# A fused attention and feed-forward kernel: bias product, column-sum copy, key turn, small steps and TensorE order moved

### What is the reference?

```python
def reference(x, wq, bq, wu, bu, gamma, beta, fc1_q, fc1_scales, fc1_bias, fc2_q, fc2_scales, fc2_bias):
    xn = layernorm(x)                                  # x: (2, 2048, 256)
    # attention: 16 heads of 16 values, one projection for q, k and v
    q = einsum('bse,oe->bso', xn, wq) + bq
    qh = q.reshape(16, b, s, 16)                       # kh = vh = qh
    attn = softmax(einsum('hbqd,hbkd->hbqk', qh, qh) / 16)
    out = einsum('hbqk,hbkd->hbqd', attn, qh).reshape(b, s, 256)
    s = einsum('bse,oe->bso', out, wu) + bu
    # feed-forward with 128-grouped integer weights
    h = layernorm(xn) * gamma + beta
    y = silu(h @ dequant(fc1_q, fc1_scales) + fc1_bias)   # 256 -> 1024
    z = y @ dequant(fc2_q, fc2_scales) + fc2_bias         # 1024 -> 256
    return x + s * silu(xn + 0.5 * z)
```

### Which lines change?

The bias product (`bq_ps`) moves ahead of the turn of group 0's rows, inside the first warm-up, which goes from 7 and 3 products to 5 and 1. ACT's copy of the negative column sums of wq (`minus_w_sum`) moves behind its copy of the first queries, and its PSUM place moves to another bank; PE's second score half now waits for it. The turn of keys 1 to 3 of group 0 moves behind the first score half. The three `centre` steps leave the generator of small steps, and the counts of steps drawn at each place are now given by unit. PE_ORDER is a new string with the same numbers of S, P and X. Nothing that is computed changes.

```diff
@@ -33,8 +33,8 @@
 K_ROWS = 4 * HD
 COPIES = P // K_ROWS
 LATER = GROUPS - 1
-WARM = (7, 3, 8, 3)
-REST_STEPS = (20, {2: 1, 3: 4}, 4)
+WARM = (5, 1, 8, 3)
+REST_STEPS = {"opening": 6, "first rows": 6, ("keys", 1): 4, ("raw", 2): 3, ("raw", 3): 3, ("keys", 2): 4}
 RING = 6
 SCORE_SLOTS = 3
 CHUNKS = GROUPS * CH
@@ -53,10 +53,10 @@
 
 
 PE_ORDER = (
-    "SSSSSPXSSSPXSSXPXSSPSSXPSSPSXPXSSSXPPSXSPSSSPXSSXPSSXSPXSSPXPSSSXP"
-    "SPSSSPSXPSSPXSSPSSXSSPSPSSXPSSXPSSXPXSSSPXSPSSXPSSXPXSSSXPSSXP"
-    "SPSSPXSSPSSXPXSSSPXSSPSSXPSSPSSXPSSPPSSSPXSSPXSSPSSXPXSSSXP"
-    "SSPPSSXSPSXSSPPSSSXPSSPSSXPSSXSPSSPXSSPSSXPSSXPSSPPP"
+    "SSSSSPXPXSSXSSXPSSXSPSSPPSSSXPXSSPXSSSPXSSPPSXSSSXPSSXPXSSXPPSSSXSP"
+    "SPSSPSSXSPXSSPPSSXSSPPSSSXPXSSSPXPSXSSPSSXSPSXPSSXPXSSSXPXSSP"
+    "PSSPSSXPSSXSSPPSSXSSPXSSPSSPPSSSXPSXSSPSPSSXSPSSXPSSPSSXP"
+    "SSPSSPPXSSSXPXSSSPPSSXSSPPSSXPSSSXPXSSSXPSSXPSSXPSSPPP"
 )
 
 
@@ -355,7 +355,7 @@
         key_bank, first_key_ps = [acc_ps[1]] * GROUPS, bank[2][:, 0:P]
         raw_ps = [bank[0][:, 0:EMB], acc_ps[0][:, 0:EMB], acc_ps[1][:, 0:EMB], acc_ps[1][:, 0:EMB]]
         x0_ps = bank[5][:, 0:EH * P]
-        w_sum_ps, bq_ps, top0_ps = bank[1][:, 0:EMB], bank[3][:, EMB:2 * EMB], bank[3][:, 0:P]
+        w_sum_ps, bq_ps, top0_ps = bank[2][:, P:P + EMB], bank[3][:, EMB:2 * EMB], bank[3][:, 0:P]
         FIRST_KEYS, REST_KEYS = slice(0, 4), slice(4, CH)
 
         def spread_keys(part, which):
@@ -520,14 +520,12 @@
             act.dma_start(bq_sb[:, :], bq_row).then_inc(bq_loaded, 16)
             act.wait_ge(ones_ready, 1)
             act.activation(warm_exp[:, :], ones[:, 0:1], ACT.Exp)
+            act.wait_ge(bq_in_psum, 1)
+            act.activation(bq_by_place.rearrange("p (c h d) -> p c h d", h=EH, d=HD),
+                           bq_ps.rearrange("p (h d c) -> p c h d", h=EH, d=HD), ACT.Copy).then_inc(bq_saved, 1)
             act.wait_ge(x0_turned, 1)
             act.activation(x0_T[:, :, :], x0_ps.rearrange("p (h n) -> p h n", h=EH), ACT.Copy).then_inc(x0_T_ready, 1)
             act.dma_start(xT[:, 1:GROUPS, :, :].rearrange("p g h n -> p g (h n)"), x_cols[:, 1:GROUPS, :]).then_inc(x_cols_loaded, 16)
-            act.wait_ge(bq_in_psum, 1)
-            act.activation(bq_by_place.rearrange("p (c h d) -> p c h d", h=EH, d=HD),
-                           bq_ps.rearrange("p (h d c) -> p c h d", h=EH, d=HD), ACT.Copy).then_inc(bq_saved, 1)
-            act.wait_ge(w_sum_in_psum, 1)
-            act.activation(minus_w_sum, w_sum_ps, ACT.Copy).then_inc(w_sum_saved, 1)
             act.wait_ge(q0_hi_ready, 1)
             act.activation(spread_keys(0, FIRST_KEYS), row_part(0, FIRST_KEYS), ACT.Copy).then_inc(key_hi_spread[0], 1)
             act.wait_ge(values_ready, 1)
@@ -539,6 +537,9 @@
                                .to_broadcast([P, CH // 2, 2, HD]), ACT.Copy).then_inc(query_lo_spread, 1)
             act.wait_ge(query_bank_turned, 1)
             act.activation(queries[:, 0, 0:4, :].rearrange("p c n -> p (c n)"), query_bank[0], ACT.Copy).then_inc(queries0_ready[0], 1)
+            act.wait_ge(keys0_ready, 1)
+            act.wait_ge(w_sum_in_psum, 1)
+            act.activation(minus_w_sum, w_sum_ps, ACT.Copy).then_inc(w_sum_saved, 1)
 
             def tanh(again, f):
 
@@ -650,11 +651,6 @@
                     dve.wait_ge(step, g)
                     dve.bn_aggr(ln_mv[:, g, :], stats[:, g, :]).then_inc(step, 1)
                     yield
-                dve.wait_ge(w_sum_saved, 1)
-                dve.wait_ge(step, 2 * LATER)
-                dve.wait_ge(raw_in_psum, 2)
-                centre(1, raw_ps[1])
-                yield
                 dve.tensor_scalar(ln_half[:, 1:GROUPS], ln_mv[:, 1:GROUPS, 1], EPS, -0.5, ALU.add, ALU.mult).then_inc(step, 1)
                 yield
 
@@ -663,12 +659,6 @@
                 yield
                 yield from inverse_deviation(step, 2 * LATER + 2, 1, 2 * GROUPS)
                 dve.wait_ge(step, 2 * LATER + 2 + 2 + 3 * NEWTON)
-                for g in range(2, GROUPS):
-                    dve.wait_ge(side_in_psum, side_count(0, ("raw", g)))
-                    centre(g, raw_ps[g])
-                    dve.wait_ge(centred, g)
-                    dve.sem_inc(side_free, 1)
-                    yield
                 dve.wait_ge(bq_rows_loaded, 16)
                 for g in range(1, GROUPS):
                     dve.wait_ge(centred, LATER)
@@ -723,7 +713,13 @@
             dve.tensor_copy(queries[:, 0, 4:8, :].rearrange("p c n -> p (c n)"), query_bank[1]).then_inc(queries0_ready[1], 1)
             dve.wait_ge(key_bank_turned, 2)
             dve.tensor_copy(keys[:, 0, 1:4, :].rearrange("p c n -> p (c n)"), key_bank[0][:, P:4 * P]).then_inc(keys0_ready, 1)
-            for _ in range(REST_STEPS[0]):
+            for _ in range(REST_STEPS["opening"]):
+                next(rest)
+            dve.wait_ge(w_sum_saved, 1)
+            dve.wait_ge(ln_step[1], 2 * LATER)
+            dve.wait_ge(raw_in_psum, 2)
+            centre(1, raw_ps[1])
+            for _ in range(REST_STEPS["first rows"]):
                 next(rest)
 
             def bank_of(again, unit):
@@ -894,8 +890,10 @@
                 elif kind == "turn_x":
                     turn_x(*which)
                 elif kind == "raw":
-                    for _ in range(REST_STEPS[1][which[0]]):
-                        next(rest)
+                    dve.wait_ge(side_in_psum, side_count(0, unit))
+                    centre(which[0], raw_ps[which[0]])
+                    dve.wait_ge(centred, which[0])
+                    dve.sem_inc(side_free, 1)
                 elif kind == "tops":
                     dve.wait_ge(side_in_psum, side_count(0, unit))
                     head_shifts(1, GROUPS, bank_of(0, unit)[:, 0:LATER * P])
@@ -910,9 +908,9 @@
                     hidden(0, which[0] - 1)
                 if unit == ("fc2", 0, 1):
                     hidden(0, FC - 1)
+                for _ in range(REST_STEPS.get(unit, 0)):
+                    next(rest)
                 if unit == ("keys", 2):
-                    for _ in range(REST_STEPS[2]):
-                        next(rest)
                     halve_scales()
                 if unit in FC1_UNITS:
                     next(rest, None)
@@ -1032,14 +1030,14 @@
 
             pe.wait_ge(ones_ready, 1)
             keep_warm(bank[4], WARM[0])
+            pe.wait_ge(bq_loaded, 16)
+            pe.matmul(bq_ps, ones[0:1, :], bq_sb[:, :], start=True, stop=True).then_inc(bq_in_psum, 1)
+            keep_warm(bank[4], WARM[1])
             pe.wait_ge(ident_ready, 2)
             pe.wait_ge(first_centred, 1)
             for h in range(EH):
                 mm = pe.transpose(x0_ps[:, h * P:(h + 1) * P], x0_centred[:, h * P:(h + 1) * P], ident[:, :])
             mm.then_inc(x0_turned, 1)
-            pe.wait_ge(bq_loaded, 16)
-            pe.matmul(bq_ps, ones[0:1, :], bq_sb[:, :], start=True, stop=True).then_inc(bq_in_psum, 1)
-            keep_warm(bank[4], WARM[1])
             pe.wait_ge(x0_T_ready, 1)
             pe.wait_ge(wq_loaded, 16)
             raw(0).then_inc(raw_in_psum, 1)
@@ -1060,7 +1058,6 @@
             pe.wait_ge(query_hi_spread, 2)
             pe.wait_ge(query_lo_spread, 2)
             turn_queries0(1)
-            turn_keys0(1, 4).then_inc(key_bank_turned, 1)
 
             def side(again, unit):
 
@@ -1156,6 +1153,7 @@
                         pe.wait_ge(queries0_ready[h], 1)
                     if n == 1:
                         pe.wait_ge(shift_ready, 1)
+                        pe.wait_ge(w_sum_saved, 1)
                 elif not again and c == 0 and h == 0:
                     pe.wait_ge(stacked[g], 16 * STACKS)
                 if n >= SCORE_SLOTS:
@@ -1217,6 +1215,8 @@
                 for i, (halves, _, chunks, _) in enumerate(STEPS):
                     for n in halves:
                         score_half(again, n)
+                        if n == 0 and not again:
+                            turn_keys0(1, 4).then_inc(key_bank_turned, 1)
                         if n in RAW_BEHIND and not again:
                             pe.wait_ge(x_cols_loaded, 16)
                             raw(RAW_BEHIND[n]).then_inc(raw_in_psum, 1)
```

### What did one profiled run look like?

One profiled execution on the slowest core, in us unless ns is written; L12 is line 12 of the kernel. 1 busy time (PEld: TensorE's weight loads), 2 busy tenths in 40 slices (PEclk: granted clock), 3 DMA queues, 4 the chain that ended last, 5 costly groups with the idle time before them and its releaser, 6 DMA issues.

```text
span 168.8 us, 3226 instructions; the slowest of 8 cores (166.6 to 168.8 us)
## 1 busy us (share of the span) xinstructions
PE 158.0 (94%) x985; PEld 64.8 (38%) x985; DVE 72.9 (43%) x165; ACT 140.5 (83%) x148; POOL 36.3 (21%) x50
## 2 busy tenths in 40 slices
PE   6998999999999999999999999999999999999860
PEld 6686443333343224333333335333332443332250
DVE  1437638855345771155355944110338311313270
ACT  3116996968997999999999998999989999999600
POOL 6024305467001313033425204000000000000370
PEclk9999999999999999999999999999999999999997
DMA  5599200099999999970000000000000000000023
GB/s 104 171 267 304 63 4 0 5 138 108 115 114 114 119 113 112 121 76 0 0 0 0 6 0 0 4 0 0 0 4 2 0 0 4 0 0 0 0 72 76
DMA packets 9465, 9.35 MB, mean 55 GB/s; under 512 B 1121, under 2 KB 8674, under 8 KB 9186
## 3 DMA queue, kind: packets, MB, share of 16 engines
q1 hardware_dynamic: 9296, 8.68, 37.0%
q10 hardware_dynamic: 146, 0.39, 0.8%
HBM read 3.83 MB, written 0.52 MB: 26 GB/s over the span
## 4 chain that ended last, share of the span: by engine, by line
PE 79%; DVE 8%; issue 5%; ACT 3%; DMA 2%; DVEq 0%; ACTq 0%
PE accs L1180 33%; PE scores L1140 21%; PE accs L1132 6%; PE accs L1122 6%; ACT ring L561 2%; PE accs L1030 2%; PE accs L1196 2%; DMA x_in<-x_rows 2%; PE accs L1109 1%; DVE hn L683 1%; PE scores L1048 1%; PE scores L1030 1%; DVE y_pre L781 1%; PE scores L1006 1%; DVE q_rows L675 1%
## 5 line engine op out<-in xcount | busy, mean ns | idle before, releaser
L561 ACT ACTIVATE ring<-scores,shift 128x1024 f32<-128x1024 f32 x128 | 131.6, 1129 | 7.3 <-PE scores L1140 6.7
L1180 PE MATMUL accs<-ring,values 128*32 128x512 f32 x512 | 67.4, 603 | 0.8 <-ACT ring L561 0.5
L1140 PE MATMUL scores<-queries,keys 64*128 64x512 f32 x256 | 48.5, 450 | 0.6 <-DVE queries L723 0.3
L1140 PEld LDWEIGHTS scores<-queries,keys 64*128 64x128 f32 x256 | 21.7, 184 | 43.1 <-issue 41.8
L805 DVE SCALAR_TENSOR_TENSOR u_half<-accs,s_eighth,u_half 128x512 f32<-128x512 f32 x14 | 10.5, 751 | 31.7 <-PE accs L1132 31.7
L1180 PEld LDWEIGHTS accs<-ring,values 128*32 128x32 f32 x512 | 10.7, 108 | 22.4 <-issue 22.1
L488 POOL TENSOR_SCALAR y_hi<-y_sb 128x512 fp32r<-128x512 f32 x8 | 5.0, 621 | 48.2 <-DVE y_sb L794 48.2
L500 POOL TENSOR_TENSOR xn<-hT,hn 128x256 f32<-128x256 f32 x3 | 2.2, 742 | 53.3 <-DVE hn L811 53.3
L785 DVE SCALAR_TENSOR_TENSOR y_pre<-accs,cols,y_pre 128x512 f32<-128x512 f32 x8 | 6.0, 751 | 12.9 <-PE accs L1122 12.9
L781 DVE TENSOR_SCALAR y_pre<-accs,cols 128x512 f32<-128x512 f32 x8 | 6.5, 811 | 10.5 <-PE accs L1122 10.5
L490 POOL TENSOR_TENSOR y_lo<-y_sb,y_hi 128x512 fp32r<-128x512 f32 x8 | 10.2, 1280 | 1.2
(11 more groups left out here) (116 smaller groups left out, 116.0 us busy)
## 6 DMA issues: line engine op xcount, KB each, us to landing
w_int<-fc_q SPq DMA_DIRECT2D x2, 1024.0 KB, 9.6
keys<-q_hi SPq DMA_DIRECT2D x12, 128.0 KB, 7.8
keys<-q_lo SPq DMA_DIRECT2D x12, 128.0 KB, 8.9
queries<-q_hi SPq DMA_DIRECT2D x12, 64.0 KB, 7.3
queries<-q_lo SPq DMA_DIRECT2D x12, 64.0 KB, 9.0
out_cols<-xn SPq DMA_DIRECT2D x4, 128.0 KB, 3.2
x_in<-x_rows SPq DMA_DIRECT2D x1, 384.0 KB, 5.0
xT<-x_cols ACTq DMA_DIRECT2D x1, 384.0 KB, 3.3
```

The lines of the kernel that those rows point to most:

```text
L561: act.activation(ring[:, n % RING, :], score_ps[n % SCORE_SLOTS], ACT.Exp, bias=0.0 if again else shift[:, g:g + 1], scale=SCALE).then_inc ...
L1140: mm = pe.matmul(target[:, b * QT:(b + 1) * QT], keys[half, g, c, :], queries[half, g, 4 * h:4 * h + 4, :].rearrange("p c n -> p (c n)"), ...
L1180: mm = pe.matmul(acc_ps[g % 2][q * VW:(q + 1) * VW, :], values[:, g, c, :], ring[:, (2 * t + q // 2) % RING, q % 2 * QT:(q % 2 + 1) * QT], ...
```

### How fast was the old version?

| | before |
|---|---|
| median of 3 runs | 170.46 us (170.45 to 171.54) |
| profiled execution, its time | 170.31 us |
| its span on the slowest core | 168.8 us |
| PE busy | 158.0 us (94%) |
| ACT busy | 140.5 us (83%) |
| DVE busy | 72.9 us (43%) |
| POOL busy | 36.3 us (21%) |
| ACT exponentials (L561), 128 of them | 131.6 us busy, 1129 ns each |
| PE weighings (L1180) | 67.4 us busy |
| PE scores (L1140) | 48.5 us busy |
| share of PE in the chain that ended last | 79% |

### Did it help?

Run time went up by 0.61%.

| | before | after |
|---|---|---|
| median of 20 runs | 170.81 us | 171.64 us |
| profiled execution, its time | 170.31 us | 171.37 us |
| its span on the slowest core | 168.8 us | 169.8 us |

The ratio of after to before is 1.0061, with a 95% interval of 1.0043 to 1.0079: the changed kernel is slower by about 0.6%, or 1.0 us, and not faster by 2.4 us. One run of each kernel, near 189 us, had one die at a lower clock and is left out of the ratio.

The account below looks back on a forecast made before the run. The prediction took TensorE and ScalarE, both nearly always busy, to bound the loop. From 170.46 us it took 2.1 us off the opening, 0.3 us off the loop and nothing off the tail: 168.1 us, between 166.6 and 169.7 us.

Parts of the forecast that it names:

- 2.1 us in the opening: Opening: with the raw product earlier and a shorter path to first scores, the first exponential moves from 15.63 to about 13.5 us.
- 0.3 us in the loop: Loop before 30 us: more weighings side by side and spread VectorE steps make TensorE wait less for VectorE, -0.3 us.
- the tail is untouched: Tail, after the loop: the change was to leave it as it is, adding nothing to the sum.
- not 6.6: Opening: group 0's raw product was to start at about 6.6 us instead of 8.23 us, 1.6 us earlier.
- the loop has almost no slack in which an earlier start could get lost: Loop, 50 to 80 us: TensorE busy 29.75 and ScalarE 28.75 of 30 us, so an earlier start should be kept.
- falls where TensorE waits for exponentials anyway: Turn of keys 1 to 3, about 0.5 us: leaves the path to first scores for a place where TensorE waits.
- The feared way to the other side: Loop start: chunk 1's weighing and a side product before score half 5 run ScalarE dry; 1.5 us lost twice, 171.1 us.

### Why was the prediction wrong?

The prediction was 168.1 us (166.6 to 169.7), a gain of 2.4 us: 2.1 us in the opening, 0.3 us in the loop, nothing in the tail. The kernel after took 171.64 us against 170.81 us, slower by 0.6% (interval 0.43% to 0.79%), or 1.0 us. Of the 3.4 us between the two, about 1 us is the tail's; the other 2 us and more are gains that the opening and the loop didn't give.

**The main cause of the loss: the last store lands about 1 us later, since an instruction fetch of TensorE's stream has moved onto it.** The step "the tail is untouched" failed. Its instructions are indeed untouched and start as before, but from the start of the last exponential to the end of the core it now takes 11.84 us instead of 10.88 us in the mean of 8 cores: 0.96 us, or 0.56% of 170 us. The greatest time from the issue of a store to its landing rose from 2.9 to 3.6 us before to 3.8 to 5.0 us after. At that time two 16 KB packets of the instruction queue are on their way together, 1.2 to 3.1 us long each; before, the first of them ran some 3 us earlier and was done. This is shown by intervention: with 48 waits that are already met added to TensorE's stream in the loop, and the whole change kept, that packet moved by about 7 us, the tail went back to 10.95 us and the kernel took 170.19 us against 170.27 us (ratio 0.998, 0.9962 to 1.0). It isn't all that lengthens a last store: with two of the warm-up products of the kernel before cut to one row, the packet came as early as before, and yet two of eight cores had tails of 11.4 and 11.6 us. The Trainium skill, Runtime: NRT & Kernel Launch, section Instruction fetch mechanics, says that a sequencer refills its instructions in blocks of 16 KiB, 256 instructions, through a DMA queue that it drives itself, and that the cost is mostly hidden. The packets of 16 KB agree; that the cost is hidden doesn't hold at the end, where it is about 1 us here, and the measurement decides.

So the change itself is worth about nothing, neither a loss nor the 2.4 us: 0.998 with the fetch out of the way. The reasons are in the two other sums.

**The opening gained 1.3 us and not 2.1 us, and only on the slow cores.** The raw product starts at 6.91 us, not 6.6, and the first exponential of the latest core moved from 15.63 to 14.32 us, not to 13.5. From the start of the raw product to the first exponential that core takes 7.4 us, as the latest one before, although the turn of keys 1 to 3 (0.49 us) has left this stretch. The turn was counted at its length, but most of it had run beside ScalarE's copy of the queries, for which the first scores wait anyway: they started 0.31 us behind the end of that copy before and start 0.14 us behind it now. And that much goes to turns at TensorE's lower rate, as the first turns of the queries take 0.94 us instead of 0.63 us. On the core that starts first they take 0.63 us, the second warm-up takes 0.83 us instead of 1.49 us, and the stretch 6.4 us. The slowest core alone had been read, and that hid the rest: before, four of the eight cores ran the first four matmuls of the raw product in 1.03 us and the others in 1.71 to 1.91 us, so their first exponentials lay between 12.4 and 15.6 us. After, all eight take 2.04 us, at the lower rate, and the first exponential lies between 13.3 and 14.3 us: the mean went only from 13.81 to 13.73 us. The move took the slow cores' delay away and the fast cores' rate with it. That one-row products ahead of the raw product are enough for that was shown by itself, in one trace: with two of the seven warm-up products of the kernel before cut to one row, no core had the higher rate (1.71 to 1.91 us on all 8).

**The loop gave the gain of the opening back.** The step "the loop has almost no slack in which an earlier start could get lost" was drawn from a window at 50 to 80 us, where nothing changed; what was overlooked stands at the loop's beginning (the moved turn at 13.55 us, VectorE's standstill at 17 us). On the latest core the last exponential starts at 158.09 us, against 157.67 and 158.29 us in two traces of the kernel before. Three terms can be told apart by the time from first to last exponential. On the cores whose first exponential comes last, 142.04 us before and 143.77 us after, they add up to the 1.7 us between them:

- The new order and its small steps were to bring -0.3 us. On cores where no small step of VectorE took over 0.7 us the loop is 142.0 to 142.2 us before and 142.4 to 142.5 us with the new order and the old opening: +0.4 us.
- The turn of keys 1 to 3 "falls where TensorE waits for exponentials anyway": it doesn't. With it and the column-sum copy moved as well, the loop is 143.0 to 143.2 us, +0.65 us, and the turn takes 0.55 us. With these two and the bias product moved and the old order kept, ScalarE has a gap of 0.48 us behind its fifth exponential on all cores; with the bias product moved alone it is 0.10 us. (The turn and the copy were not run apart.)
- VectorE stands while GpSimd rounds the weights. The rounding takes 1.90 us and starts when the weights land, at 14.6 to 17.2 us before and 15.9 to 17.9 us after; an opening that is done earlier puts VectorE's small steps on it. Steps on 7 columns took 1.69 to 1.82 us there, and the loop of the three such cores is 143.6 to 143.9 instead of 143.1 us; with the rounding in eight pieces a step of this kind took 0.26 us and all cores had 143.07 to 143.14 us. The Trainium skill, SBUF — State Buffer, section Who interferes with whom, says that GpSimd's ports are VectorE's second pair, and that where both need it the instruction that was issued first holds it to its end and the other blocks fully. The rows agree: both end together. In the kernel before, the cores with an early start paid this already (143.5 to 144.8 us), and of the late ones, which set its time, most didn't (142.0 us).

**The feared way to the other side was not the reason**, though its time, 171.1 us, came close. It said that the new head of the order lets ScalarE run dry early and that this is never made up, at a price of 3 us. ScalarE does run dry: behind its fifth exponential it stands 2.6 to 3.4 us. But with the new order and the old opening, where it stands 2.3 us on cores without a standstill of VectorE, the loop is only 0.4 us longer; the old order has gaps of 1.4 and 1.5 us at 27 and 36 us that the new one doesn't have. With the first 17 letters of the old order put back the kernel took 172.73 us, with a loop 1.2 us longer, as the gaps then come later. What holds that kernel up wasn't followed further.

**What stays open** is why so small changes moved the fetch. A different number of TensorE's instructions moves it, as the 48 waits show, and moving the bias product takes four warm-up products away. But the new order with the old opening has as many instructions as the kernel before (3226 in both profiles), and its fetch moved too. Of four kernels with a part of the change (the opening's moves, the bias product, the order, all but the bias product) none had a tail as short as before. Nor do the records show in which way the fetch holds the store back; on most cores after, one issuing instruction took 2.3 to 3.5 us instead of 0.4 to 2.1, but with the bias product moved alone four cores had it at 0.4 us and their last store landed just as late.

### What carries over to other kernels?

Split the time of two kernels at two or three marks on all cores before explaining it (first and last step of the loop, the end): here that put the loss in a stretch whose code is the same. When such a stretch differs, look at the instruction queue's packets beside the last stores, and try a few satisfied waits in the busiest engine's stream; and don't take a change for a loss or a gain of 0.5% until that is ruled out. Read the opening of all cores and not of the slowest alone. An opening that is made faster moves everything behind it onto whatever comes at a time of its own, here the landing of weights and the GpSimd work that it starts.

### What did the hardware show that I had not expected?

- A final store of 128 KB landed about 1 us later here when two fetches of 16 KB of instructions ran beside it. Such a fetch took 0.9 to 1.5 us when it ran ahead of the store, and up to 3.1 us beside it. They come every 16 to 22 us in the second half of the loop (core 0 of the kernel after: 94.0, 109.8, 125.3, 141.7, 163.4 us); no run here tests what they cost there.
- Forty-eight satisfied waits on TensorE cost nothing that the loop shows: 143.39 us with them, 143.44 us without, in the mean of 8 cores.
- TensorE's higher rate came on four of eight cores before the raw product, in the same program, and on none when two earlier products used one row instead of 128. The same four products took 1.03 us at one rate and 1.91 us at the other, while the granted clock column showed 1.00 for both, so there the durations have to be read. The Trainium skill, TensorE: Matmul & The Clock Gate, section Part 1: The HAM clock gate, has the rates as 1.2 and 2.4 GHz, set by how busy the engine has been. The two lengths, a factor of 1.85 apart, agree roughly.
